# A decoder layer with routed experts: router product and what follows it one round later in the joined loop

**Profile.** The page is one execution under the profiler, slowest core; times in us unless marked ns, Lnnn a source line. Parts: engine busy times, 40 slices in busy tenths (PEclk is TensorE's granted clock), DMA queues, the critical chain, the costliest instruction groups (busy, mean ns, idle before and its releaser), DMA issues.

```text
span 1232.8 us, 34814 instructions
## 1 busy us (share of the span) xinstructions
PE 1035.1 (84%) x9360; PEld 886.4 (72%) x9360; DVE 772.5 (63%) x2729; ACT 545.9 (44%) x1307; POOL 511.0 (41%) x640
## 2 busy tenths in 40 slices
PE   6999999988677678787875598889898889899983
PEld 5899999877677677776764476777777777776862
DVE  6788888866454554565644665666666666664365
ACT  3566666647455455565643123333333333333233
POOL 1122222223434434454545135555555555556353
PEclk9999999998878888889878999999999999999897
DMA  9666666631212212222252555666666666667893
GB/s 279 173 202 197 197 197 197 193 97 60 78 64 77 82 63 77 81 82 80 78 162 76 97 147 180 190 207 199 210 189 199 211 191 204 210 183 265 268 398 129
DMA packets 149705, 199.33 MB, mean 162 GB/s; under 512 B 19613, under 2 KB 120470, under 8 KB 149656
## 3 DMA queue, kind: packets, MB, share of 16 engines
q1 hardware_dynamic: 84104, 107.23, 28.3%
q10 hardware_dynamic: 45456, 39.37, 11.6%
q0 software_dynamic: 20096, 52.15, 11.6%
HBM read 106.45 MB, written 96.40 MB: 165 GB/s over the span
## 4 chain that ended last, share of the span: by engine, by line
PE 37%; issue 17%; DVE 16%; DVEq 11%; another core or an unknown queue 8%; ACT 6%; DMA 2%; ACTq 1%; POOL 0%; POOLq 0%
PE psum L913 5%; PE psum L687 4%; DVE uxt L1980 3%; DVEq L2016 3%; PE psum L924 2%; PE psum L700 2%; PE psum L746 2%; PE psum L711 2%; DVE arena L2059 2%; PE psum L1016 2%; PE psum L675 2%; DVEq L2059 2%; PE psum L890 2%; PE psum L725 2%
## 5 line engine op out<-in xcount | busy, mean ns | idle before, releaser
L1453 POOL DMA_INDIRECT expert_results<-arena,udest x224 | 227.6, 1016 | 215.2 <-ACT arena L1349 157.5
L1434 POOL DMA_INDIRECT expert_rows<-row,dest x192 | 185.3, 965 | 234.9 <-ACT row L1264 142.1
L2059 DVE COPY arena<-arena 128x512 f32 x224 | 81.9, 426 | 73.5 <-PE psum L989 39.0
L1359 ACT ACTIVATE arena<-psum 128x256 f32<-128x256 f32 x56 | 21.5, 385 | 238.1 <-issue 192.0
L913 PE MATMUL psum<-x2t,attic 128*128 128x128 f32 x768 | 121.7, 319 | 0.7 <-issue 0.7
L913 PEld LDWEIGHTS psum<-x2t,attic 128*128 128x128 f32 x768 | 117.2, 233 | 3.7 <-issue 1.4
L1349 ACT ACTIVATE arena<-psum,uweight 128x256 f32<-128x256 f32 x224 | 87.7, 475 | 71.8 <-PE psum L989 39.1
L1057 PE MATMUL psum<-uxt,arena 128*128 128x128 f32 x896 | 116.1, 282 | 0.7 <-issue 0.6
L1057 PEld LDWEIGHTS psum<-uxt,arena 128*128 128x128 f32 x896 | 105.0, 192 | 10.9 <-issue 10.8
L985 PE MATMUL psum<-arena 128*128 128x256 f32 x448 | 108.1, 383 | 1.7 <-DVE arena L2059 1.6
L2016 DVE COPY arena<-arena 128x384 f32 x224 | 82.2, 388 | 33.8 <-issue 24.7
(11 more groups left out here) (235 smaller groups left out, 2154.5 us busy)
## 6 DMA issues: line engine op xcount, KB each, us to landing
expert_rows<-attic SPq DMA_DIRECT2D x64, 548.0 KB, 5.2
arena<-expert_rows ACTq DMA_DIRECT2D x222, 137.0 KB
arena<-in_w_experts SPq DMA_DIRECT2D x64, 256.0 KB
arena<-in_w_experts SPq DMA_DIRECT2D x64, 192.0 KB
arena<-expert_results SPq DMA_DIRECT2D x32, 384.0 KB, 6.0
attic<-expert_results SPq DMA_DIRECT2D x4, 1536.0 KB, 20.9
arena<-expert_results SPq DMA_DIRECT2D x4, 1536.0 KB, 10.1
attic<-in_x SPq DMA_DIRECT2D x32, 128.0 KB, 2.2
```

The lines of the kernel that those rows point to most:

```text
L1434: pool.indirect_dma_start(listd, bass.IndirectOffsetOnAxis(ap=dest[u][:, j:j + 1], axis=0), row[u][:], None).then_inc(sem(f"scatter{u}"), 16)
L1453: pool.indirect_dma_start(yd, bass.IndirectOffsetOnAxis(ap=udest[u][:, v:v + 1], axis=0), uy[:, 4 * u + v, :], None, bounds_check=T * K - ...
L2059: dve.tensor_copy(uw[:, 4 * u + v, W1:UW], ring2[:, bass.ds(e & (WS2 - 1), 1), :].rearrange("p a n -> p (a n)"))\
```

**Starting point.**

- time, median of 3 runs: 1245.25 us (1232.91 to 1256.73)
- profiled execution: 1234.66 us, span 1232.8 us, mean granted TensorE clock 0.937
- TensorE products busy: 1035.1 us, 84%
- VectorE busy: 772.5 us, 63%
- ScalarE busy: 545.9 us, 44%
- GpSimd busy: 511.0 us, 41%

**Computes.**

```python
x = layernorm(x + attn(x))
x = layernorm(x + xattn(x, ctx))          # W * Y @ wo, Y a group norm, W = relu(x @ wg)
def ffn(x):                               # E, I, K = 64, 176, 6
    probs = softmax(x @ gate_w.T)
    topk_w, topk_idx = top_k(probs, K)
    topk_w = topk_w / sum(topk_w)
    combine = sum(one_hot(topk_idx, E) * topk_w[..., None], axis=1)
    h = silu(einsum('th,eih->tei', x, experts_w1))
    y = einsum('tei,ehi->teh', h, experts_w2)
    routed_out = einsum('teh,te->th', y, combine)
    g, u = split(x @ shared_gate_up.T, 2)
    return routed_out + silu(g) * u @ shared_down.T
x = layernorm(x + ffn(x))
```

**Patch.** In the joined loop the router product (`router`), the ranks, the eviction of the transposed row (`x2t_evac`), the eviction of the logits, the top six, all page steps, the destinations and what ScalarE prepares for the scatter each get a lag that is one greater, so they handle a given tile one round later. `x2_transpose`, `shared_up`, `shared_down`, `th_g` and the stages of the cross-attention keep their lags. On TensorE the router product moves up, ahead of `c_out`; on ScalarE `x2t_evac` moves to the place after `apply2`. Steps of tiles 0 and 1 leave the hand-written head. What would fall into round NT + 4 for the last tile stands by hand behind the loop.

```diff
--- before.py
+++ after.py
@@ -942,18 +942,17 @@
             at(router, 0)
             at(c_out, 3)
             at(c_z_gate, 4, 4)
-            at(ranks, 0)
             at(c_project, 2)
             at(x2_transpose, 1, 4)
             at(c_transpose, 3)
-            at(router, 1)
             at(c_out, 4)
             at(shared_up(0), 0)
             at(shared_up(1), 0)
 
-            tiles(pe, [(0, c_z_gate), (4, two(ranks)), (2, two(c_project)), (3, x2_transpose), (0, two(c_out)),
-                       (1, two(c_transpose)), (3, two(router)), (4, two(but_last(shared_up(0)))), (5, two(shared_down)),
+            tiles(pe, [(0, c_z_gate), (5, two(ranks)), (2, two(c_project)), (3, x2_transpose), (4, two(router)),
+                       (0, two(c_out)), (1, two(c_transpose)), (4, two(but_last(shared_up(0)))), (5, two(shared_down)),
                        (4, two(but_last(shared_up(1))))], 4, until=4, since=5)
+            at(ranks, NT - 1)
 
 
 
@@ -1301,27 +1300,25 @@
             at(z_evac, 3)
             at(w_evac, 3)
             at(lg_evac, 0)
-            exp_table(0, 0)
             at(scale_shift, 2)
-            at(top6_negative, 0)
-            at(above_top, 0, 4)
-            at(top6_float, 0, 4)
-            sqrt_table(0, 0)
             at(pair_root, 3)
             at(apply2, 1, 4)
             at(group_apply, 3)
-            at(x2t_evac, 1)
             at(z_evac, 4)
             at(w_evac, 4)
-            at(lg_evac, 1)
             at(scale_shift, 3)
             exp_table(0, 0)
             at(th_g, 0)
             sqrt_table(0, 0)
 
-            tiles(act, [(1, two(pair_root)), (3, apply2), (0, two(z_evac)), (1, two(group_apply)), (4, two(top6_negative)), (3, two(x2t_evac)),
-                        (4, top6_float), (0, two(w_evac)), (1, two(scale_shift)), (3, two(lg_evac)),
-                        (4, exp_table), (4, above_top), (4, two(th_g)), (4, sqrt_table)], ways=4, ahead=8, since=5)
+            tiles(act, [(1, two(pair_root)), (3, apply2), (4, two(x2t_evac)), (0, two(z_evac)), (1, two(group_apply)),
+                        (5, two(top6_negative)), (5, top6_float), (0, two(w_evac)), (4, two(lg_evac)), (1, two(scale_shift)),
+                        (5, exp_table), (5, above_top), (4, two(but_last(th_g))), (5, sqrt_table)], ways=4, until=4, since=5)
+            exp_table(0, 0)
+            at(top6_negative, NT - 1)
+            at(top6_float, NT - 1, 4)
+            at(above_top, NT - 1, 4)
+            at(th_g, NT - 1)
 
             act.preload_act_table(ACT.Silu)
             act.wait_ge(sem("counted"), 1)
@@ -1768,9 +1765,9 @@
                 dve.tensor_tensor(fill[:], after[:], need[:], ALU.subtract).then_inc(sem("page_steps"), 1)
 
             def page_beyond(k, u):
-                if isinstance(k, int) and NT - 3 <= 2 * k + u <= NT - 2:
-                    pair_inverse(2 * k + u + 3, (u + 1) % 2)
-                    pair_product(2 * k + u + 3, (u + 1) % 2)
+                if isinstance(k, int) and NT - 4 <= 2 * k + u <= NT - 3:
+                    pair_inverse(2 * k + u + 4, u)
+                    pair_product(2 * k + u + 4, u)
                 dve.wait_ge(*paged("start", 2 * k + u))
                 dve.scalar_tensor_tensor(jump[:], offset[:], float(CHOSEN + P), pages[u][:], ALU.is_ge, ALU.mult)                   .then_inc(sem("page_steps"), 1)
 
@@ -1863,18 +1860,6 @@
             at(top6_mask, 0)
             at(top6_index, 0)
             at(top6_keep, 0)
-            at(page_offsets, 0)
-            at(page_need, 0)
-            at(page_start, 0)
-            at(page_filled, 0)
-            at(page_beyond, 0)
-            at(page_taken, 0)
-            at(page_base, 0)
-            at(page_place, 0)
-            at(page_moved, 0)
-            at(page_kept, 0)
-            at(page_top, 0)
-            at(destinations, 0, 4)
             at(group_sums, 3)
             at(group_mean, 3)
             at(pair_in("gn", 0, 0), 3, 4)
@@ -1888,22 +1873,28 @@
             at(group_mean, 4)
             at(pair_in("ln2", 1, 2), 2, 4)
             at(pair_in("gn", 0, 0), 4, 4)
-            at(top6, 1)
-            at(top6_only, 1)
-            at(top6_out, 1)
-            at(top6_mask, 1)
-            at(top6_index, 1)
-            at(top6_keep, 1)
             at(gated, 3)
 
-            tiles(dve, [(1, pair_rstd), (6, add_shared), (1, pair_shift), (5, two(shared_gate)), (4, two(page_offsets)),
-                        (4, two(page_need)), (4, two(page_start)), (5, two(shared_mul)), (4, two(page_filled)),
-                        (4, two(page_beyond)), (4, two(page_taken)), (2, two(residual2)), (4, two(page_base)),
-                        (2, two(sums2)), (4, two(page_place)), (2, two(mean2)), (0, two(group_sums)),
-                        (2, pair_in("ln2", 1, 2)), (0, two(group_mean)), (4, two(page_moved)), (4, two(page_kept)),
-                        (4, two(page_top)), (0, pair_in("gn", 0, 0)), (3, two(top6)), (4, destinations),
-                        (3, two(top6_only)), (3, two(top6_index)), (3, two(top6_out)), (3, two(top6_keep)), (1, two(gated)),
-                        (3, two(top6_mask))], 4, until=4, since=5)
+            tiles(dve, [(1, pair_rstd), (6, add_shared), (1, pair_shift), (5, two(shared_gate)), (5, two(page_offsets)),
+                        (5, two(page_need)), (5, two(page_start)), (5, two(shared_mul)), (5, two(page_filled)),
+                        (5, two(page_beyond)), (5, two(page_taken)), (2, two(residual2)), (5, two(page_base)),
+                        (2, two(sums2)), (5, two(page_place)), (2, two(mean2)), (0, two(group_sums)),
+                        (2, pair_in("ln2", 1, 2)), (0, two(group_mean)), (5, two(page_moved)), (5, two(page_kept)),
+                        (5, two(page_top)), (0, pair_in("gn", 0, 0)), (4, two(top6)), (5, destinations),
+                        (4, two(top6_only)), (4, two(top6_index)), (4, two(top6_out)), (4, two(top6_keep)), (1, two(gated)),
+                        (4, two(top6_mask))], 4, until=4, since=5)
+            at(page_offsets, NT - 1)
+            at(page_need, NT - 1)
+            at(page_start, NT - 1)
+            at(page_filled, NT - 1)
+            at(page_beyond, NT - 1)
+            at(page_taken, NT - 1)
+            at(page_base, NT - 1)
+            at(page_place, NT - 1)
+            at(page_moved, NT - 1)
+            at(page_kept, NT - 1)
+            at(page_top, NT - 1)
+            at(destinations, NT - 1, 4)
 
 
 
```

**After the run.** Run time went down by 0.63%.

| | before | after |
|---|---|---|
| time, median of 42 runs | 1245.29 us (1220.05 to 1258.89) | 1224.22 us (1214.82 to 1235.07) |
| ratio to before | | 0.9937, 95% interval 0.9906 to 0.9968 |
| profiled execution | 1234.66 us, span 1232.8 us | 1231.58 us, span 1229.7 us |

The ratio, 0.63% less, compares only the runs within 1.5% of each kernel's fastest; since the kernel before scatters over 39 us and the changed one over 20 us, that leaves out most of the long runs of the kernel before; the medians stand 21 us apart. So the change is worth between nothing and 21 us, about 8 us by the comparison, and it narrows the scatter.

The account below looks back on a forecast made before the run. TensorE was taken as the joined loop's busiest engine, stalled by the order of transpose, eviction and router product. Rounds 26 us plus clock 8 minus tail 6 gave 28 us less, 1217 us, between 1183 and 1245.

Parts of the forecast that it names:

- The router product waits for the eviction, and the change takes that wait away: Joined loop, TensorE: 18.4 us idle before the router product in 160 us, nearly all for the transposed row's eviction.
- 1.4 us per round can go, and two thirds of it, 0.95 us, will: Joined loop: 18.4 us of waits over 13 rounds; 0.95 us saved in some 27 rounds, 26 us.
- The clock gives back 0.3 us per round: Joined loop, TensorE: the clock may give back 0.3 us per round more, 8 us.
- The prediction's 0.83: Joined loop: claimed mean granted clock of 0.83.
- Its price, 2.88 us: TensorE: 12 shared products took 2.88 us after a wait of 4.36 us, 1.50 us in a round without a wait.
- The tail costs 6 us: Behind the joined loop: the last tile's router, top six, ranks and page steps in series, about 6 us more.
- Nothing for the head: Start of the joined loop: the forecast sum had no term for it.
- The other way round, TensorE's records run ahead of its work and nothing is won: Joined loop: idle time is mostly slow products; new 0.4 us wait and tail give 1262 us; slower by over 2%: 0.06.

Follow-up runs that it names:

- later traces: Traces of unchanged repeats of both kernels: 24 rounds took 302.4 us in the kernel before, 285.5 and 284.9 us in the changed kernel.
- the first pair: Profiled executions of the kernel before and the changed kernel in the main comparison: 1234.66 us and 1231.58 us.
- the second set: Changed kernel repeated without further edits beside the kernel before: 1216.4 us against 1216.3 us, ratio 1.0040.

**Why the prediction was right about the wait, and its sum too large.**

The prediction was 1217 us, 28 us less, between 1183 and 1245 us, with 0.52 for a gain over 2%. Measured were 1224.22 us in the median and a ratio of 0.9937 (0.9906 to 0.9968), about 8 us less; in a repeat with 10 and 32 runs the ratio was 1.0040 (0.9983 to 1.0097).

**Main cause.** The kernel before was held by TensorE's chain, with the router's wait in it; the change shortened that chain until a ring through ScalarE held the round (a chain of waits that leads from a stage of one round to the same stage of the next), and that ring lies only 0.4 to 0.7 us per round below. So the idle time before the router product went (18.4 to 1.0 us in 160 us of the loop) and came back before c_project, the output product of the cross-attention (6.6 to 29.9 us); the 27 rounds gave 14.4 us, and the last tile's steps behind the loop took 10.4 us back. Two pairs of runs speak for the handover. 1.0 us more products per round on TensorE cost the kernel before 2.8% (1.9 to 3.7%), and the changed one nothing (1.0034 beside 1.0040 for the changed kernel without them); the 24 rounds from tile 4 to tile 28 became 23 to 25 us longer in the first and 2 us shorter in the second. Part of this difference is the clock, which rose from 0.88 to 0.93 in the changed kernel alone. A table load of 1.28 us more per round on ScalarE cost the changed kernel 28 to 36 us (1251.9 us). For the kernel before the timed runs leave the cost open, between nothing and 17 us (1226.7 us, where seven runs without it took 1207.7 to 1249.8 us); in the traces its 24 rounds did not become longer (289.6 us against 301.2 and 302.4 us). The ring is read in one round of 11.8 us in a second trace of the changed kernel. ScalarE:

```profile
489.41 0.60 ACT L1229 ACTIVATE row<-attic,pair_sh,pair_rs 128x256 f32<-128x256 f32 x1 [0.85 <-DVE pair_sh L1678]
...
495.94 0.81 ACT L1237 ACTIVATE yt<-psum,c_beta,c_gamma 128x128 f32<-128x128 f32 x2 [3.07 <-remote]
496.77 1.28 ACT L1278 ACT_TABLE_LOAD   x1
498.06 0.30 ACT L1262 ACTIVATE above<-top,ntop 128x6 f32 x1
498.27 0.28 ACT L1263 ACTIVATE row<-top,ntop 128x6 f32<-128x6 f32 x1
498.46 0.47 ACT L1275 ACTIVATE arena<-psum 128x384 f32<-128x384 f32 x1
498.95 1.28 ACT L1281 ACT_TABLE_LOAD   x1
500.24 0.20 ACT L1207 ACTIVATE pair_rt<-pair_ve 128x2 f32<-128x2 f32 x1
...
501.22 0.60 ACT L1229 ACTIVATE row<-attic,pair_sh,pair_rs 128x256 f32<-128x256 f32 x1 [0.68 <-DVE pair_sh L1678]
...
502.25 0.56 ACT L1216 ACTIVATE gn_y<-psum,pair_sh,pair_rs 128x256 f32<-128x256 f32 x1
...
507.98 0.81 ACT L1237 ACTIVATE yt<-psum,c_beta,c_gamma 128x128 f32<-128x128 f32 x2 [4.58 <-remote]
```

VectorE and TensorE of the same round take it up:

```profile
500.48 0.17 DVE L1669 RECIPROCAL pair_rs<-pair_rt 128x2 f32<-128x2 f32 x1 [2.22 <-ACT pair_rt L1207]
500.69 0.42 DVE L1830 TENSOR_TENSOR xall<-psum,row 128x256 f32 x1
501.03 0.15 DVE L1678 TENSOR_TENSOR pair_sh<-pair_nm,pair_rs 128x2 f32<-128x2 f32 x1
```
```profile
501.17 1.13 PE L874 MATMUL psum<-attic,gt 128*128 128x256 f32 x4 [0.85 <-DVE xall L1830]
...
502.48 0.56 PE L890 MATMUL psum<-c_wgate,x2t 128*128 128x64 f32 x4
502.96 0.68 PE L858 MATMUL psum<-attic,zt 128*128 128x128 f32 x4
503.48 0.38 PE L866 MATMUL psum<-c_ident,gn_y 128*128 128x128 f32 x2
```

From the group norm's scale and shift (495.94 us) to the root's end (500.44 us) ScalarE works without a gap, 2.56 us of it table loads; VectorE needs 0.7 us to the pair's shift, and in that time TensorE's c_project is let go. c_project, transpose, router, c_out and the group norm's transpose follow, recorded to 503.86 us. The next scale and shift, which waits for that transpose, starts only at 507.98 us. So about 4 of this round's 12.0 us lie between the recorded end and the waiter's start, and the records do not say what TensorE does in them (see the last part). The ring crosses three engines of which none is recorded busy all the time. ScalarE is busy 56% of the loop, and that is why its share did not warn.

The Trainium skill, "ScalarE: Activation LUTs", section "What ACT_TABLE_LOAD costs", gives about 1283 ns for a load, and the trace agrees (1283 ns). The page adds a drain of about 1.38 us to every switch; this trace shows none, the load starting 0.02 us behind the instruction before it and the next instruction 0.01 us behind the load, and an added load lengthened a round by 0.8 to 1.1 us.

**Step by step.**

- *The router product waits for the eviction, and the change takes that wait away:* right. Its idle time fell from 18.4 to 1.0 us in 160 us.
- *1.4 us per round can go, and two thirds of it, 0.95 us, will:* this step failed. It took a wait's length for its worth, without asking what would end last once it was gone. The wait came back at c_project (6.6 to 29.9 us in 160 us of the loop), and a round became 0.37 us shorter (12.55 to 12.18 us), or 0.70 us between two later traces (12.60 to 11.90 us). The 27 rounds gave 14.4 us in the first pair, where 26 us were forecast and 8 us more for the clock.
- *The clock gives back 0.3 us per round:* not shown. The mean granted clock rose from 0.87 to 0.89 in 289 us. TensorE's busy time in the 24 middle rounds fell from 232.8 to 223.0 us in the first pair, 0.4 us a round and as much as the rounds became shorter; but in the later traces it was 225.8 us before and 222.1 and 226.5 us after, while the rounds became 17 us shorter. The prediction's 0.83 is the clock of one stretch of 60 us. Its price, 2.88 us for 12 shared products behind the wait against 1.50 us without one, compares different halves of a tile's 24: the second half took 1.50 us in the round with the wait too. The first half took 2.31 us in the round that it was compared with and 1.56 us in the round before that, so the slowing is there, but it varies.
- *The tail costs 6 us:* the mechanism was right, the size was 10.4 us; 8 to 9 us in the later traces. What the prediction left out is that the last router product waits for VectorE to read the previous tile's ranks out of the same PSUM bank (7.85 us), and that the tables' products took 15.6 us in place of 8.6, at a lower clock (0.71 against 0.84).
- *Nothing for the head:* it became 5.2 us shorter (4.3 us in the later traces); the page steps of tile 0 and the router of tile 1 left it, which would explain that.
- *The other way round, TensorE's records run ahead of its work and nothing is won:* the records do run ahead (below), but the added products show that the changed kernel had room on TensorE for at least the 10 us by which its busy time grew in 24 rounds.

The median of 1224 us lies near the 1217 us forecast although the parts of the sum did not come out: the rounds gave 14.4 us where 34 were forecast, the tail took 10.4 us in place of 6, and the head gave 5.2 us that were not in the sum. With the kernel before at 1216.3 us in another set of runs and the changed one at 1216.4 us there, that nearness is luck.

**What stays open.** The kernel before scatters by 37 to 55 us within one set of runs, with medians of 1216.3, 1216.2, 1247.3 and 1245.3 us in four sets; the changed kernel's two medians differ by 8 us. The four sets ran at different times and the later three on three different chips. Why the kernel before is fast in some runs was not found: its two traces are of executions of 1234.7 and 1224.4 us, and none shows one near 1200 us. From the loop's start to the expert loop the traces of the second set give the change 10 to 18 us, where its medians (1216.4 and 1216.3 us) give nothing. Four products more per round on TensorE did not make it fast; a load more on ScalarE seems to (one trace: 289.6 us for 24 rounds against 301.2 us, with no router wait), but the timed runs are too few to call that shown.

**What to carry to other kernels.**

Before a wait is priced, look for the ring behind it: follow one round from an instruction to its next occurrence across all engines, and set the gain at the distance to the second-longest ring, not at the length of the wait. To find which engine holds a round, add a known small cost to each in turn, in both versions; an engine busy 56% of the time can hold it. And if stages move one round later, walk the last tile, with the PSUM banks that it shares: the loop's gain is paid back there.

**What the runs showed of the hardware.**

- A load of the same table written twice in a row costs nothing, because it does not reach the program that runs: the trace holds 33 loads at that line and 34838 instructions, both ways. A doubled cost has to be looked up in the trace before its time is believed.
- Results of TensorE can reach the other engines long after the end that the records give. In the changed kernel's tail the down product was recorded from 642.66 to 645.02 us, and VectorE's read of it, which waited for nothing else that the lists name, started at 652.89 us; in full rounds ScalarE's scale and shift started up to 5.0 us behind the recorded end of the transpose that it waits for (552.12 us against 547.08 us). If the work really ends later than recorded, TensorE's idle time in such rows is an upper bound. The Trainium skill, "TensorE: Matmul & The Clock Gate", section "Seeing it yourself", warns that the trace's single clock events on this chip are not to be fully trusted; it says nothing of the ends of products, and no run here shows where the lag comes from.
- More work can be free twice: in the changed kernel four products more per round took otherwise idle time, and the granted clock rose from 0.88 to 0.93 with them. In the kernel before, with waits of 41.6 us in 160 us left around them, they did not raise it (0.87).
